# Reordering a retention layer across five engines and sharing a row's transfers between two issuing queues

## The chip, the cores and the metric

One Trainium2 chip, one of its cores. The time is the device time of one execution in microseconds (us); lower is better. The engines are named as in the profile: PE (TensorE, matmuls; PEld is its weight loads), DVE (VectorE), ACT (ScalarE), POOL (GpSimd) and SP (SyncE, which here issues transfers; SPq is its queue). PSUM is the memory that PE writes, eight banks of 512 f32 columns; SBUF is the working memory.

## The reference

Two decoder layers on x of 8 x 256 x 128 (2048 rows of 128), each with three residual parts: x + part(layernorm(x)). Layer 0 has a gated recurrent attention, a stabilized attention on a context and a mixture of eight experts with a shared one. Layer 1, in which the change lies, has

```python
# retention
q, v = x @ Wq.T, x @ Wv.T
state = scan(state_t = lam_h * state_{t-1} + v_t)         # along the row
y = layernorm(q * state) * ln_gamma + ln_beta
x = x + (y * silu(x @ Wg.T)) @ Wo.T
# cross-attention, 16 heads of 8
q, k, v = x_n @ Wq.T + bq, ctx @ Wk.T + bk, ctx @ Wv.T + bv
x = x + (softmax(q k.T) / sqrt(128) v) @ Wp.T + bp
```

and a feed-forward part with simulated quantization.

## The kernel before

The 2048 rows are worked in four chunks (NCH = 4) of 512 rows, each four tiles of 128 (TPC = 4), or in eight rows b of the batch of 256 tokens. Each engine has its own program, and semaphores order them: `wait_ge` stops an engine until a count is reached, and everything behind it on that engine waits too. The order of work on each engine is written out by hand.

**Shared expert and routed tiles (stage 3).** Behind the shared expert PE computes the cross-attention's values for all chunks (ctxT times Wv, L859), and DVE adds their bias (L1299) into v32. Then 46 routed tiles follow, each a turn of its rows (L873), four up and four down projections (L880, L888), with DVE copying the weights (L1318) and adding the bias, and POOL scattering the result to y_dram (L607).

**Retention (stage 4).** For a chunk: DVE adds the experts' results (`take_experts`, L2058) and takes the norm's statistics (`ln_stats`, L305), POOL the root (`ln_pool`, L356 and L358), DVE subtracts and scales (`ln_apply`, L326); PE turns the rows (L1592), ACT copies them out (L1834), PE projects v, q and the gate (L1601); DVE scans and multiplies (`retain`, L1945 and L1948), PE turns the result (`turn_y`, L1608), DVE takes its statistics (`inner_stats`, L1953), POOL the root (L1522), DVE subtracts and scales (`inner_apply`, L1964), PE turns it back (`turn_back`, L1616), DVE scales and shifts (L1973) and multiplies with the gate's silu of ACT (L1978), PE projects (`output`, L1624) and DVE adds to X (`add`, L1983). A loop over k runs these parts as a pipeline with a lag for each.

**Cross-attention (stage 5).** For a chunk the next norm (`norm_next`, `turn_x` L1634), then for a row b: `prep` projects q and k (L1648, L1649), ACT evacuates them with their bias (`take_qk`, L1845, one buffer qk_f), POOL splits each number into three bf16 parts (`split`, L1536 to L1542), SP stores the parts to DRAM (`store_parts`, L1464) and reads them back in twelve transfers, six for the queries (L1475) and six for the keys (L1476), into a stack of partitions (`stack`). POOL also adds the output bias to X (`bias`, L1528). Then PE's `first` (L1663) computes scores from which DVE takes maxima (L1987), these go through PE, ACT and a POOL transfer into the stack (L1547), and `second` (L1688), exp on ACT and `values` (L1699) follow. `first` runs 13 steps of eight a row ahead of `second`. The row b + 3 is evacuated in row b, so that its split, store and stack run under the steps between.

Of the kernel before, what the change touches and what calls it, by code (L numbers as in the profile page):

```python
# [26 lines left out]
def prog(nc, a, out):  # L27
# [12 lines left out]
    with ctx:  # L40
# [313 lines left out]
        def ln_pool(pool, s, c):  # L354
# [100 lines left out]
            "ve2_ready", "rstd2_ready", "yn_ready", "ynT_ps", "zlin_ready", "z_ready", "o_ps", "x_added", "y_in0", "y_in1", "y_in2", "y_in3", "y_added")})  # L455

        with nc.Block() as block:
# [1002 lines left out]
            def _(sp):  # L1460
# [5 lines left out]
                def stack(b):  # L1466
# [3 lines left out]
                    for par in range(HG):  # L1470
                        rows = parts_dram[b][:, :, ts(par, HROW), :].rearrange("n m (d g) t -> n m d (g t)", g=NG)
                        for lo, hi in RUNS:
# [31 lines left out]
            def _(pool):  # L1504
                ln_pool(pool, s4, 1)
# [9 lines left out]
                for c in range(NCH + 2):  # L1515
                    if 2 <= c < NCH:
                        ln_pool(pool, s4, c)
                    if c >= 2:
                        pool.wait_ge(s4["mv2_ready"], TPC * (c - 1))
                        pool.tensor_scalar(ve2[:], mv2[:, :, 1], EPS_LN, None, ALU.add).then_inc(s4["ve2_ready"], 1)  # L1520
                        pool.wait_ge(s4["ve2_ready"], c - 1)
                        pool.tensor_tensor(rstd2[:], ve2[:], ln_half[:], ALU.pow).then_inc(s4["rstd2_ready"], 1)  # L1522
# [57 lines left out]
            def _(pe):  # L1580
# [5 lines left out]
                def project(c):  # L1586
# [602 lines left out]
```

## Time and profile before

| what | value |
|---|---|
| runs shown | 723.53, 721.99, 718.96 us; median 721.99 |
| the profiled execution | 723.14 us, its span 721.4 us |
| busy share of the span | PE 69%, DVE 64%, ACT 38%, POOL 36% |
| mean granted clock of PE | 0.81 of 2.4 GHz |
| retention, 393 to 452 us | PE 34.5 us busy, DVE 39.9, ACT 6.2, POOL 13.4 |
| after it up to the first scores, 452 to 476 us | PE 8.3 us busy, DVE 11.3, POOL 15.4 |

The span runs from the first to the last instruction; the 1.7 us between it and the execution's time lie around it. A timeline row gives start and length in us, engine, line, operation, output and input; in brackets stands how long the engine was idle before it and what ended that. Granted clock 1.00 is 2.4 GHz and 0.50 is 1.2 GHz. A row of the table of stretches gives the stretch and its length, the busy us and the number of instructions of PE, PEld, DVE, ACT and POOL, the granted clock, the DMA engines' mean busy share and GB/s. Busy time is not a cost by itself: what counts in a stage is which wait ends last.

### The profile page before, as it was taken

What the parts mean: (1) busy time and instruction counts of PE and PEld (TensorE: products, weight loads), DVE (VectorE), ACT (ScalarE), POOL (GpSimd) and SP (SyncE); (2) the same over time, 40 slices, a digit from 0 to 9 for tenths busy, and PEclk for the clock granted to TensorE, in tenths of its full rate; (3) what the DMA queues carried; (4) which work ended last, traced back from release to release, by engine and by line L of the source; (5) the groups of instructions that cost most, each with busy time, mean ns of one, the idle gap of its engine ahead of it and who ended that gap; (6) DMA issues with size and microseconds to landing.
All of it is one profiled execution on the core that took longest, in us unless ns stands there. A gap on an engine that the chain in (4) does not pass through costs nothing. (4 is left out here: it accounts for less than half of the span.)

```text
span 721.4 us, 11228 instructions
## 1 busy us (share of the span) xinstructions
PE 499.8 (69%) x3597; PEld 347.9 (48%) x3597; DVE 459.6 (64%) x1111; ACT 276.4 (38%) x560; POOL 261.5 (36%) x319
## 2 busy tenths in 40 slices
PE   2289868779457789799999465246878787676007
PEld 1165557666235547799997224122333333232007
DVE  1193689996338775444574668477769695276994
ACT  1123400000458345265554100113657567436643
POOL 0620043454137737566456112642223211001910
PEclk9555989999869789999999657555989999979557
DMA  6490000000047031414211400222222210000001
GB/s 163 114 168 2 0 1 0 0 0 1 3 147 204 2 124 53 122 49 130 93 35 34 117 0 0 76 75 70 69 70 68 81 34 3 1 0 1 0 0 58
DMA packets 47119, 39.14 MB, mean 54 GB/s; under 512 B 5894, under 2 KB 41930, under 8 KB 47066
## 3 DMA queue, kind: packets, MB, share of 16 engines
q1 hardware_dynamic: 44058, 33.14, 17.2%
q0 software_dynamic: 3008, 5.34, 2.3%
q8 instruction: 28, 0.46, 0.3%
q14 instruction: 25, 0.20, 0.1%
HBM read 24.68 MB, written 12.53 MB: 52 GB/s over the span
## 5 line engine op out<-in xcount | busy, mean ns | idle before, releaser
L1987 DVE TENSOR_REDUCE neg_max<-PS 128x4 f32<-128x1024 f32 x64 | 76.4, 1221 | 26.2 <-PE PS L1663 25.6
L1851 ACT ACTIVATE pt<-PS 128x1024 f32<-128x1024 f32 x64 | 65.5, 1024 | 46.1 <-PE PS L1688 45.9
L500 POOL TENSOR_TENSOR qs<-state,qT 128x1024 f32<-128x1024 f32 x16 | 38.0, 2388 | 89.2 <-DVE state L1120 72.2
L1038 ACT ACTIVATE hid<-PS,b1T 128x128 f32<-128x128 f32 x184 | 52.3, 368 | 36.8 <-PE PS L880 36.8
L607 POOL DMA_INDIRECT y_dram<-hid,xs x46 | 45.2, 984 | 38.9 <-DVE hid L1329 34.6
L1120 DVE TENSOR_TENSOR_SCAN state<-rhoT,upd 128x256 f32<-128x256 f32 x64 | 54.8, 916 | 1.2
L880 PE MATMUL PS<-hid 128*128 128x128 f32 x368 | 51.0, 283 | 3.2 <-DVE hid L1320 3.1
L688 PE MATMUL PS<-wo_rep,qs 128*128 128x128 f32 x256 | 38.1, 320 | 19.2 <-POOL qs L500 19.2
L888 PE MATMUL PS<-w2a,hid 128*128 x368 | 48.9, 276 | 1.3 <-ACT hid L1038 1.3
L880 PEld LDWEIGHTS PS<-hid 128*128 128x128 f32 x368 | 45.7, 195 | 4.1 <-DVE hid L1320 3.8
L688 PEld LDWEIGHTS PS<-wo_rep,qs 128*128 128x128 f32 x256 | 36.8, 233 | 22.3 <-issue 22.3
L888 PEld LDWEIGHTS PS<-w2a,hid 128*128 128x128 f32 x368 | 44.8, 192 | 1.8 <-issue 1.8
L1699 PE MATMUL PS<-pt,v 128*32 128x256 f32 x512 | 44.0, 420 | 1.1 <-ACT avT L1857 0.6
L326 DVE TENSOR_SCALAR xnw<-X,mv,rstd 128x128 f32<-128x128 f32 x76 | 25.9, 406 | 26.2 <-POOL rstd L358 20.1
L1663 PE MATMUL PS<-k_st,q_st 61*128 61x256 bf16 x256 | 29.4, 318 | 18.1 <-DMA k_st<-parts_dram 10.2
L941 ACT COPY xnT<-PS 128x512 f32 x4 | 2.3, 585 | 101.8 <-PE PS L714 101.8
L580 POOL DMA_INDIRECT xs_dram<-wq_pair,pos_u x32 | 31.5, 985 | 19.1 <-DVE pos_u L1267 9.4
L356 POOL TENSOR_SCALAR ve<-mv 128x4 f32<-128x4 f32 x24 | 6.2, 258 | 80.9 <-DVE mv L308 80.7
L1688 PE MATMUL PS<-q_st,k_st 64*128 64x256 bf16 x256 | 26.9, 290 | 11.2 <-ACT pt L1851 8.3
L1318 DVE COPY hid<-w1a 128x512 f32 x46 | 20.2, 439 | 19.7 <-issue 12.8
L1547 POOL DMA_DIRECT2D q_st<-max_rows x16 | 9.5, 597 | 58.8 <-ACT max_rows L1863 58.8
L677 PE MATMUL PS<-xnT,wk_rep 128*128 (+1 forms) x128 | 29.1, 380 | 1.5 <-DVE upd L1114 1.5
(345 smaller groups left out, 1131.0 us busy)
## 6 DMA issues: line engine op xcount, KB each, us to landing
max_bc<-max_dram SPq DMA_DIRECT2D x8, 512.0 KB, 3.9
xs_dram<-pad_rows SPq DMA_DIRECT2D x4, 774.0 KB, 14.5
parts_dram<-qk_parts SPq DMA_DIRECT2D x8, 384.0 KB, 3.3
w2a<-in_L_ffn_We SPq DMA_DIRECT2D x8, 256.0 KB, 5.5
w1a<-in_L_ffn_We SPq DMA_DIRECT2D x1, 2048.0 KB, 9.1
xs<-xs_dram SPq DMA_DIRECT2D x2, 774.0 KB, 8.6
q_st<-parts_dram SPq DMA_DIRECT2D x16, 96.0 KB
k_st<-parts_dram SPq DMA_DIRECT2D x16, 96.0 KB
```

Source lines behind the costliest of these rows:

```text
L500: pool.tensor_tensor(qs[g][:], state[g][:], qT[:, ds(b * T, T)].unsqueeze(1).broadcast_to([P, HALF, T]), ALU.mult).then_inc(s1[f"qs{g}"], 1)
L580: pool.indirect_dma_start(xs_dram[:, :], bass.IndirectOffsetOnAxis(pos_u[:, k, n:n + 1], 0), xr[:, n, :], None).then_inc(s3[f"sent{g}_{j}" ...
L607: pool.indirect_dma_start(y_dram[:, :], bass.IndirectOffsetOnAxis(rows, 0), y_buf[i % NY][:], None).then_inc(s3[f"y_out{i % NY}"], 16)
L688: t = pe.matmul(PS[:, 4 + n, 0:D], qs[k // HALF][:, k % HALF, ts(n, P)], wo_rep[:, k, :], start=(k == 0), stop=(k == DK - 1))
L880: t = pe.matmul(PS[:, i % 2, ts(k, P)], w1s[i % 2][:, k, :], xsT[i % 2], start=True, stop=True)
L888: t = pe.matmul(PS[:, 4 + i % 2, 0:D], hid2[i % 2][:, k, :], w2f[:, ds(off + k * D, D)], start=(k == 0), stop=(k == IC - 1))
L1038: act.activation(hid2[i % 2][:, k, :], PS[:, i % 2, ts(k, P)], ACT.Silu, bias=b1T[:, ds(now + k, 1)]).then_inc(s3["t_hid"], 1)
L1120: dve.tensor_tensor_scan(state[g][:, k, :], rhoT[:, cols], upd[g][:, k, :], 0.0, ALU.mult, ALU.add).then_inc(s1[f"scan{g}"], 1)
L1663: t = pe.matmul(PS[:, 2 * (f % 2) + h, ts(n, T)], q_st[b % NST][rows, g, ts(n, P)], k_st[b % NST][rows, g, :], start=True, stop=True)
L1699: t = pe.matmul(PS[32 * j:32 * j + 32, 6, ts(G % 2, T)], v32[:, b * TPB + m, 4 * u + j, :], pt[(2 * G + j // 2) % NPB][:, j % 2, m, :], st ...
L1851: act.activation(pt[n % NPB][:], PS[:, 4:6, :].rearrange("p h (n t) -> p h n t", t=T), ACT.Exp).then_inc(s5["exp_ready"], 1)
L1987: dve.tensor_reduce(neg_max[:, :, :, g].rearrange("p n h -> p h n"), PS[:, ts(f % 2, HG), :].rearrange("p h (n t) -> p h n t", t=T), axis= ...
```

## The change

The value projection with its bias leaves stage 3 and comes into retention: PE adds the bias by a second matmul from a lane of ones, and ACT copies the result into v32. ACT takes over the subtract-and-scale of chunks 1 to 3 (`apply_rows`) and of the inner norm (`inner_apply`) in the form scale times x plus a number that POOL prepares (nb, nb2: minus mean times root), and the scale and shift ahead of the gate (`scale_back`). The lagged loops of PE, ACT, DVE and POOL become written-out orders. In POOL the splits of rows 0 to 2 stand ahead of the four bias sums. ACT issues the key transfers of row 0 (`k_stack`), SP those of the queries. The diff without its lists of semaphore names and buffers:

```diff
-for c in range(NCH):
-    if c >= 2:
-        pe.wait_ge(s2["v_ready"], c - 1)
-    else:
-        pe.wait_ge(s3["hid_ready"], IC * NCH)
-    for j in range(TPC):
-        t = pe.matmul(PS[:, 2 + c % 2, ts(j, P)], ctxT[:, ts(c * TPC + j, P)], WT["L1_xattn_Wv"], start=True, stop=True)
-    t.then_inc(s2["v_ps"], 1)
...
-for c in range(NCH):
-    dve.wait_ge(s2["v_ps"], c + 1)
-    bias = xv_bias[:].unsqueeze(1).broadcast_to([P, TPC, D]).rearrange("p n (h d) -> p n h d", d=DK)
-    for j in range(TPC):
-        t = dve.tensor_tensor(v32[:, c * TPC + j, :, 0:DK], PS[:, 2 + c % 2, ts(j, P)].rearrange("p (h d) -> p h d", d=DK),
-                              bias[:, j], ALU.add)
-    t.then_inc(s2["v_ready"], 1)
...
+            if b:
+                sp.dma_start(k_st[b % NST][to].rearrange("r g t -> r (g t)"), rows[1, KP[lo]:KP[hi - 1] + 1]).then_inc(s5[f"stack_in{b % NST}"], 16)
...
+def shift_rows(c):
+    if c == 1:
+        for i in range(NY):
+            pool.wait_ge(s3[f"y_out{i}"], 16 * ((NTI - 1 - i) // NY + 1))
+    ln_pool(pool, s4, c)
+    pool.tensor_tensor(nb[c % 2][:], mv[c % 2][:, :, 0], rstd[c % 2][:], ALU.mult).then_inc(s4["nb_step"], 1)
+    pool.wait_ge(s4["nb_step"], 2 * c - 1)
+    pool.tensor_scalar(nb[c % 2][:], nb[c % 2][:], -1.0, None, ALU.mult).then_inc(s4["nb_step"], 1)
+
+def inner_root(c):
+    pool.wait_ge(s4["mv2_ready"], TPC * (c + 1))
+    pool.tensor_scalar(ve2[:], mv2[:, :, 1], EPS_LN, None, ALU.add).then_inc(s4["ve2_ready"], 1)
+    pool.wait_ge(s4["ve2_ready"], c + 1)
+    if c:
+        pool.wait_ge(s4["yn_ready"], TPC * c)
+    pool.tensor_tensor(rstd2[:], ve2[:], ln_half[:], ALU.pow).then_inc(s4["rstd2_ready"], 1)
+    pool.wait_ge(s4["rstd2_ready"], c + 1)
+    pool.tensor_tensor(nb2[:], mv2[:, :, 0], rstd2[:], ALU.mult).then_inc(s4["nb2_step"], 1)
+    pool.wait_ge(s4["nb2_step"], 2 * c + 1)
+    pool.tensor_scalar(nb2[:], nb2[:], -1.0, None, ALU.mult).then_inc(s4["nb2_step"], 1)
...
+inner_root(0)
+shift_rows(2)
+shift_rows(3)
+inner_root(1)
+inner_root(2)
...
 ln_pool(pool, s5, 0)
+inner_root(3)
 ln_pool(pool, s5, 1)
 split(0)
+ln_pool(pool, s5, 2)
 split(1)
-bias(0)
-ln_pool(pool, s5, 2)
-bias(1)
 ln_pool(pool, s5, 3)
-bias(2)
-bias(3)
 split(2)
+for c in range(NCH):
+    bias(c)
...
+def project(c):
     pe.wait_ge(s4["xnT_ready"], c + 1)
     if c:
         pe.wait_ge(s4["y_ready"], c)
-        pe.wait_ge(s4["gate_ready"], c)
     for bank, n in ((2, "v"), (1, "q"), (3, "g")):
+        if c and n == "g":
+            pe.wait_ge(s4["gate_ready"], c)
         pe.matmul(PS[:, bank, :], WT["L1_attn_W" + n], xnT[:, ts(c, CH)], start=True, stop=True).then_inc(s4["proj_ps"], 1)
+
+def project_v(c):
+    if c:
+        pe.wait_ge(s4["v_ready"], c)
+    for j in range(TPC):
+        pe.matmul(PS[:, 7, ts(j, P)], ctxT[:, ts(c * TPC + j, P)], WT["L1_xattn_Wv"], start=True, stop=False)
+        t = pe.matmul(PS[:, 7, ts(j, P)], ones_lane[:], xv_bias[0:1, :], start=False, stop=True)
+    t.then_inc(s4["v_ps"], 1)
...
+turn_rows(0)
+project(0)
+turn_y(0)
+project_v(0)
+turn_rows(1)
+project(1)
+project_v(1)
+turn_back(0)
+turn_y(1)
+project_v(2)
+turn_rows(2)
+project(2)
+turn_rows(3)
+turn_back(1)
+turn_y(2)
+output(0)
+project(3)
+for h in range(2):
+    pe.sem_inc(s5[f"xn_free{h}"], 1)
+turn_back(2)
+turn_y(3)
+output(1)
+project_v(3)
+pe.wait_ge(s4["v_ready"], NCH)
+turn_x(s5, 0)
+output(2)
+prep(0)
+turn_back(3)
+prep(1)
+output(3)
 turn_x(s5, 1)
...
+def apply_rows(c):
+    h = c % 2
...
+    for j in range(TPC):
+        act.activation(xnw[h][:, j, :], X[:, TPC * c + j, :], ACT.Identity, scale=rstd[h][:, j:j + 1], bias=nb[h][:, j:j + 1]).then_inc(s4[f"xn_ready{h}"], 1)
...
+def inner_apply(c):
...
+    for j in range(TPC):
+        act.activation(yn[c % 2][:, j, :], PS[:, 4, ts(j, P)], ACT.Identity, scale=rstd2[:, j:j + 1], bias=nb2[:, j:j + 1]).then_inc(s4["yn_ready"], 1)
...
+def scale_back(c):
...
+    act.activation(z_lin[:], PS[:, 5, :], ACT.Identity, scale=ret_par[:, 1:2], bias=ret_par[:, 2:3]).then_inc(s4["zlin_ready"], 1)
...
+turned_rows(0)
+gate_silu(0)
+apply_rows(1)
+take_v(0)
+turned_rows(1)
+gate_silu(1)
+take_v(1)
+inner_apply(0)
+scale_back(0)
+take_v(2)
+apply_rows(2)
+turned_rows(2)
+apply_rows(3)
+inner_apply(1)
+gate_silu(2)
+turned_rows(3)
+scale_back(1)
+inner_apply(2)
+gate_silu(3)
+scale_back(2)
+take_v(3)
...
-for c in range(NCH):
-    act.wait_ge(s5["xT_ps"], c + 1)
-    act.copy(xnT[:, ts(c, CH)], PS[:, 0, :]).then_inc(s5["xnT_ready"], 1)
-    if c < 3:
-        take_qk(c)
+def k_stack(b):
+    act.wait_ge(s5["parts_out"], 16 * (b + 1))
...
+            act.dma_start(k_st[b % NST][to].rearrange("r g t -> r (g t)"), rows[1, KP[lo]:KP[hi - 1] + 1]).then_inc(s5[f"stack_in{b % NST}"], 16)
+
+turned_s5(0)
+inner_apply(3)
+take_qk(0)
+scale_back(3)
+turned_s5(1)
+take_qk(1)
+k_stack(0)
+turned_s5(2)
+take_qk(2)
+turned_s5(3)
...
+retain(0)
+inner_stats(0)
+retain(1)
+take_experts(2)
+ln_stats(dve, s4, 2)
+take_experts(3)
+ln_stats(dve, s4, 3)
+gate(0)
+inner_stats(1)
+retain(2)
+inner_stats(2)
+gate(1)
+add(0)
+retain(3)
+next_stats(0)
+inner_stats(3)
+ln_apply(dve, s5, 0)
+gate(2)
+add(1)
+next_stats(1)
+add(2)
+gate(3)
+ln_apply(dve, s5, 1)
+add(3)
```

## Rows read from the trace of the kernel before

**Rows 1.** The table of stretches, retention (columns are told under time and profile).

```profile
393.00:452.00 59.00, 34.48 (x108) 19.95 (x107) 39.86 (x137) 6.15 (x11) 13.35 (x23) 0.70 0.16 38
```

**Rows 2.** Timelines of PE and DVE where the shared expert ends.

```profile
292.00 4.09 PE L859 MATMUL PS<-wT,ctxT 128*128 128x128 f32 x32
...
299.36 1.50 PE L880 MATMUL PS<-hid 128*128 128x128 f32 x8 [2.94 <-DVE hid L1320]
...
292.20 0.69 DVE L1211 TENSOR_TENSOR X<-PS,X 128x512 f32<-128x512 f32 x1 [2.88 <-PE PS L813]
...
296.93 0.17 DVE L1303 TENSOR_SCALAR wgt<-wgt 128x16 f32<-128x16 f32 x1
```

**Rows 3.** SP's timeline there, and the DMA issues (KB, us to landing).

```profile
288.73 1.81 SPq L480 DMA_DIRECT2D xs<-xs_dram  x3
...
xs<-xs_dram SPq DMA_DIRECT2D x1, 193.5 KB, 3.2
```

**Rows 4.** Timelines of DVE and POOL, start and end of retention's path.

```profile
397.69 0.69 DVE L1948 TENSOR_TENSOR yT<-PS,ret 128x512 f32<-128x512 f32 x1
...
452.14 0.61 POOL L1536 CAST qk_parts<-qk_f 128x512 bf16<-128x512 f32 x1
```

**Rows 5.** SP's timeline, first and last stack transfers of rows 0 to 2.

```profile
458.49 0.79 SPq L1475 DMA_DIRECT2D q_st<-parts_dram  x1
...
465.56 0.29 SPq L1476 DMA_DIRECT2D k_st<-parts_dram  x1
...
473.69 0.71 SPq L1475 DMA_DIRECT2D q_st<-parts_dram  x1
...
488.47 0.71 SPq L1475 DMA_DIRECT2D q_st<-parts_dram  x1
```

**Rows 6.** PE's timeline, the first scores of rows 0 and 2.

```profile
476.09 1.04 PE L1663 MATMUL PS<-k_st,q_st 61*128 61x256 bf16 x8 [1.07 <-ACT xnT L1875]
...
502.59 0.61 PE L1663 MATMUL PS<-k_st,q_st 61*128 61x256 bf16 x4 [2.48 <-DMA k_st<-parts_dram]
```

**Rows 7.** The table of stretches, 469 to 470.

```profile
469.00:470.00 1.00, 1.00 (x4) 0.67 (x4) 0.97 (x6) 0.00 (x0) 0.00 (x0) 0.50 0.12 49
```

**Rows 8.** PE's timeline in retention.

```profile
392.53 0.60 PE L1592 MATMUL PS<-ident,xnw 128*128 128x128 f32 x4
393.86 2.84 PE L1601 MATMUL PS<-xnT,wT 128*128 128x512 f32 x6 [0.73 <-ACT xnT L1834]
...
427.49 5.49 PE L1601 MATMUL PS<-xnT,wT 128*128 128x512 f32 x6 [0.67 <-ACT xnT L1834]
...
433.83 1.06 PE L1624 MATMUL PS<-wT,zT 128*128 128x128 f32 x8
...
449.05 1.22 PE L1648 MATMUL PS<-xnT,xwq_w 128*128 128x256 f32 x2 [0.67 <-ACT xnT L1875]
```

**Rows 9.** ACT's timeline, one routed tile's four activations.

```profile
386.42 1.14 ACT L1038 ACTIVATE hid<-PS,b1T 128x128 f32<-128x128 f32 x4 [1.13 <-PE PS L880]
```

**Rows 10.** The groups by line (busy us, mean ns, idle before).

```profile
L964 ACT ACTIVATE coef<-max_bc,a_col 128x128 f32<-128x128 f32 x32 | 12.4, 389 | 0.0
...
L356 POOL TENSOR_SCALAR ve<-mv 128x4 f32<-128x4 f32 x24 | 6.2, 258 | 80.9 <-DVE mv L308 80.7
...
L1528 POOL TENSOR_TENSOR X<-X,xp_bias 128x512 f32<-128x512 f32 x4 | 5.0, 1262 | 1.1 <-DVE xnw L326 0.9
```

**Rows 11.** Timelines of DVE and POOL: inner statistics, late root, maxima's transfer.

```profile
433.60 0.89 DVE L1953 BATCH_NORM_STATS2 bn<-PS 128x6 f32<-128x128 f32 x4 [1.53 <-PE PS L1608]
...
436.37 1.37 DVE L1964 TENSOR_SCALAR yn<-PS,mv,rstd 128x128 f32<-128x128 f32 x4
...
466.75 2.16 DVE L326 TENSOR_SCALAR xnw<-X,mv,rstd 128x128 f32<-128x128 f32 x4 [8.86 <-POOL rstd L358]
...
488.70 1.36 POOL L1547 DMA_DIRECT2D q_st<-max_rows  x2 [9.81 <-ACT max_rows L1863]
```

**Rows 12.** The table of stretches, PE idle.

```profile
408.00:410.00 2.00, 0.00 (x0) 0.00 (x0) 1.93 (x13) 0.00 (x0) 0.38 (x2) 0.81 0.32 66
```

More of the change, by code:

```diff
@@ L602, in _ @@
                     if i == CLEAR_TILE:
-                        pool.wait_ge(s2["v_ready"], NCH)
                         clear(pool, used)
@@ L1446, in prog @@
             z_lin = loc("z_lin", [P, CH])
+            nb = [loc(f"nb{i}", [P, TPC]) for i in range(2)]; nb2 = loc("nb2", [P, TPC])
             bn2 = loc("bn2", [P, TPC, 6]); mv2 = loc("mv2", [P, TPC, 2]); ve2 = loc("ve2", [P, TPC]); rstd2 = loc("rstd2", [P, TPC])
@@ L1504, in _ @@
             def _(pool):
-                ln_pool(pool, s4, 1)
+                def shift_rows(c):
[17 more added lines that the diff above has]
+                    pool.tensor_scalar(nb2[:], nb2[:], -1.0, None, ALU.mult).then_inc(s4["nb2_step"], 1)
+                shift_rows(1)
                 for i in range(NY):
@@ L1513, in _ @@
                 pool.wait_ge(s6["consts"], 2)
[L1515 to L1522, printed above, removed]
+                inner_root(0)
[3 more added lines that the diff above has]
+                inner_root(2)
                 def bias(c):
@@ L1584, in _, with turn_rows @@
                 pe.sem_inc(s4["xn_free1"], 1)
-                def project(c):
+                def turn_rows(c):
                     h, p = c % 2, c // 2
@@ L1758, in step @@
                         turn_x(s6, LN6_TURN.index(n))
-                for k in range(NCH + 3):
-                    for lag, part in enumerate((project, turn_y, turn_back, output)):
-                        if 0 <= k - lag < NCH:
-                            part(k - lag)
-                    if k == NCH - 1:
-                        pe.wait_ge(s4["xnT_ready"], NCH)
-                        for h in range(2):
-                            pe.sem_inc(s5[f"xn_free{h}"], 1)
-                    if k == NCH + 1:
-                        turn_x(s5, 0)
-                        prep(0)
+                turn_rows(0)
[28 more added lines that the diff above has]
+                output(3)
                 turn_x(s5, 1)
-                prep(1)
                 turn_x(s5, 2)
@@ L1871, in turned @@
                     act.copy(oT[:], PS[:, 7, 0:T]).then_inc(s5["oT_ready"], 1)
-                for c in range(NCH):
-                    act.wait_ge(s5["xT_ps"], c + 1)
-                    act.copy(xnT[:, ts(c, CH)], PS[:, 0, :]).then_inc(s5["xnT_ready"], 1)
-                    if c < 3:
-                        take_qk(c)
+                def k_stack(b):
+                    act.wait_ge(s5["parts_out"], 16 * (b + 1))
+                    for par in range(HG):
+                        rows = parts_dram[b][:, :, ts(par, HROW), :].rearrange("n m (d g) t -> n m d (g t)", g=NG)
+                        for lo, hi in RUNS:
+                            to = slice(HROW * par + DK * lo, HROW * par + DK * hi)
+                            act.dma_start(k_st[b % NST][to].rearrange("r g t -> r (g t)"), rows[1, KP[lo]:KP[hi - 1] + 1]).then_inc(s5[f"stack_in{b % NST}"], 16)
[9 more added lines that the diff above has]
+                turned_s5(3)
                 max_row(0)
@@ L1951, in inner_stats @@
                     dve.wait_ge(s4["yT_ps"], c + 1)
+                    if c:
+                        dve.wait_ge(s4["nb2_step"], 2 * c)
+                        dve.wait_ge(s4["mv2_ready"], TPC * c)
                     for j in range(TPC):
@@ L1956, in inner_stats @@
                         dve.bn_aggr(mv2[:, j, :], bn2[:, j, :]).then_inc(s4["mv2_ready"], 1)
-                def inner_apply(c):
-                    i = c % 2
-                    dve.wait_ge(s4["rstd2_ready"], c + 1)
-                    if c >= 2:
-                        dve.wait_ge(s4["ynT_ps"], c - 1)
-                    for j in range(TPC):
-                        dve.tensor_scalar(yn[i][:, j, :], PS[:, 4, ts(j, P)], mv2[:, j, 0:1], rstd2[:, j:j + 1],
-                                          ALU.subtract, ALU.mult).then_inc(s4["yn_ready"], 1)
-                    dve.wait_ge(s4["yn_ready"], TPC * c + TPC)
                 def gate(c):
                     i = c % 2
-                    dve.wait_ge(s4["ynT_ps"], c + 1)
-                    if c:
-                        dve.wait_ge(s4["z_ready"], c)
-                    dve.tensor_scalar(z_lin[:], PS[:, 5, :], ret_par[:, 1:2], ret_par[:, 2:3], ALU.mult, ALU.add).then_inc(s4["zlin_ready"], 1)
                     dve.wait_ge(s4["zlin_ready"], c + 1)
@@ L2060, in take_experts, with next_stats @@
                         dve.wait_ge(s4["y_added"], (2 * c + k + 1) * TPC)
-                for k in range(NCH + 4):
-                    for lag, part, begin in ((1, retain, 0), (0, take_experts, 2), (0, lambda c: ln_stats(dve, s4, c), 2), (2, inner_stats, 0), (3, gate, 0),
-                                             (0, lambda c: ln_apply(dve, s4, c), 1), (2, inner_apply, 0), (4, add, 0)):
-                        if begin <= k - lag < NCH:
-                            part(k - lag)
-                    if k == NCH + 1:
-                        norm_next(0)
-                    if k == NCH + 2:
-                        norm_next(1)
+                def next_stats(c):
+                    dve.wait_ge(s4["x_added"], c + 1)
+                    ln_stats(dve, s5, c)
+                retain(0)
[22 more added lines that the diff above has]
+                add(3)
                 for c in range(2, NCH):
```

21 lines of the change are left out of this document (18 added, 3 removed).

## The prediction

> **What bounds the kernel now.** I read the page first: no engine is busy for more than 69% of the span, and the chain that ended last is spread over all engines and the DMA, so the time lies in waits between them. So I cut the span by stages. From 393 to 452 us, the retention layer, PE is busy for 34.5 of 59 us and DVE for 39.9 [rows 1]: they take turns. Then I read the timelines at the three places that the change touches.
>
> The first is the seam between the shared expert and the routed tiles. DVE's last addition ends at 292.89. It then adds the bias of the cross-attention's values, and only at 296.93 turns to the routing weights; the first tile's matmul starts at 299.36 [rows 2]. The tile's rows were issued at 288.73 and took 3.2 us, so they lay there at 291.9 [rows 3].
>
> The second is the retention layer. DVE ends the first chunk's retention at 398.38, and POOL starts the first row's split at 452.14 [rows 4]: 53.8 us for four chunks, on one path through PE, DVE, ScalarE and POOL.
>
> The third is what follows the split. SP issues row 0's stack from 458.49 to 465.85, row 1's from 473.69 and row 2's from 488.47 [rows 5], and PE waits for row 2 until 502.59 [rows 6]. The steps between are 15.2, 14.8 and 14.1 us, 44.1 together. They do not end with the issuing: 3 to 4 us after SP's last issue of row 0 the DMA share is still 0.12, two of sixteen engines' worth [rows 7], and SP goes on only at 473.69. The transfers of a few engines, not the issuing, end each step.
>
> **The change part by part.** All clock times are on the scale of the trace of before.
>
> *Seam.* 32 matmul passes (4.09 us) and 16 DVE additions leave it. What is left behind DVE's last addition is what ran from 296.93 to 299.36, 2.43 us [rows 2]; it would start at 292.93, so the first tile starts at 295.4 instead of 299.36: 3.9 us earlier. If the rows' transfer were the later one, nothing would be won; that is the other end, but they are there at 291.9 [rows 3]. I take 3.9.
>
> *Retention.* ScalarE takes over DVE's subtract-and-scale of three chunks, of the inner norm, and the scale and shift of the gate's input; POOL gets two small products for each norm; DVE's statistics move forward. In return the value projection comes in, on PE with its bias as a second matmul (16 passes a chunk), and ScalarE copies it out. I follow the written order of PE and ScalarE. Prices at the high clock: four transposes 0.60, three projections 2.84, output 1.06, PE's wait for a ScalarE copy 0.73 with its hops [rows 8]; values 16/32 of 4.09 = 2.05 [rows 2]; four 128-wide activations 1.14 [rows 9]; inner statistics and root, 433.60 to 436.37, 2.77 [rows 11]. No row shows POOL's two products; the nearest POOL operation on 128x4 takes 0.26 [rows 10], so with hops 0.6, between nothing (covered) and 1.0 (twice as long).
>
> From 398.4: turn of y(0), values(0), two copies 4.0; project(1), values(1), copy, inner apply(0) 6.7; two turns, values(2), copy, apply(2), turn, copy 6.5; project(2) and three turns 4.7; inner statistics(2), root, products, apply 4.6 (output(0) and project(3), 3.9, lie under it); two turns, output(1), values(3), copy 5.0; turn of the next norm and output(2) 1.8; then projection, evacuation and hop to the split as in the trace, 449.05 to 452.14, 3.1 [rows 4, 8]. The sum is 36.4: the split starts at 434.8, 17.3 us earlier.
>
> Behind waiting instructions: ScalarE takes values(2) ahead of apply(2), so the chunk's rows wait there for PE; that wait is in the sum. If ScalarE's activations run unpipelined, 0.39 each [rows 10], a group takes 1.56 instead of 1.14, and three groups lie on the path: 1.2 us more.
>
> These are prices at 2.4 GHz. The trace has both levels in this stage (mean 0.70 [rows 1]): project(3) took 5.49 where the first took 2.84, and the output right behind it ran at the short price again [rows 8]; with PE idle from 408 to 410 the clock fell, mean 0.81 [rows 12]. The new order leaves PE no gap on the path over 2 us. Bounds: no low stretch, 0; low throughout, 22.0 us (all PE work on the path once more) and 2.9 because output(0) and project(3) then outlast their cover, 24.9. I take one set of three projections at the low level, 5.49 - 2.84 = 2.65: nearer the lower end, because a PE that was kept busy came back to the high level in these rows. So the split starts at 437.4, 14.7 us earlier.
>
> *Splits ahead of bias sums.* In the trace DVE waits 8.86 us for the third chunk's root, which stands on POOL behind the second split and the first bias sum [rows 11]. The new order takes this away and puts the four sums (1.26 each, 5.0 together [rows 10]) behind the third split, where POOL waits 9.81 us for the row maxima anyway [rows 11]. What it frees is the last turn ahead of the first scores, at 476.09 [rows 6]; but then the stacks are late next, and their pace stays. I count nothing, in gain and in cost; without the 9.81 us of cover the sums would cost 5.0.
>
> *Key transfers on ScalarE.* Six of row 0's twelve DMAs leave SP. No row shows ScalarE issuing; SP's cost 0.29 to 0.79 each [rows 5], so six take some 3.5 us beside SP's 3.7, where SP alone took 7.4. The gain lies between nothing (the same engines are at work all through) and 3.6 (all the issue time saved). The tail after the last issue is nearest to the first: I take 0.6. ScalarE is held from the store's landing for some 3.5 us; behind it stand the copies of chunks 2 and 3, which the first scores need only once row 0 has landed, some 13 us after that.
>
> The Trainium skill, "DMA: Bandwidth & Descriptors", section "Issuing engines are not separate DMA queues", says that transfers issued by SP, ScalarE and GpSimd run on the same 16 engines and interleave, so that issuing from several saves only the sequencer's issuing time. It speaks against this part: by it the sum keeps a small gain, and without it 3.6 us or more could be had. No row of this trace shows ScalarE's queue.
>
> *Sum.* Row 2's stack, and with it the steps behind it, moves by 14.7 + 0.6 = 15.3; with the seam, 19.2. Behind 502.59 each later row hangs on projection, split, store and stack as before, so all of it moves. The profiled execution took 723.14 us; 723.14 - 19.2 = 703.9. It lay 1.15 above the median of the runs shown (721.99), inside their spread. I predict 704.
>
> **The rivals.**
> *Low clock* (the other side). The value matmuls stand between PE's waits, and the clock stays at 1.2 GHz throughout the stage. For: the mean was 0.70 there [rows 1]. Against: DVE's norms, for which PE stood idle, are computed ahead now. At 24.9 us the split starts at 459.7, 7.6 us later than before; less 3.9 and 0.6 the time is 726.2, slower than before. It decides from 17.3 + 3.9 + 0.6 = 21.8 us of loss on. Half of it, 12.4, gives 713.7.
>
> *Parallel issue pays in full.* Row 0 lands 3.6 us sooner instead of 0.6: 700.9. For: issuing takes half of the 15.2 us step [rows 5]. Against: the tail after it [rows 7]. If the second queue also used other engines, half of the remaining tail of 7.8 us would go too, 3.9 more: 697.
>
> *The reorder brings nothing.* ScalarE, which serves in order, becomes the stage's bound: its waits for PE add as much as DVE's work leaves. Then only the seam is left: 719.2. For: it takes four kinds of work more. Against: at the prices above this is some 18 us of ScalarE work on a path of 36.
>
> **How the numbers follow.** Forecast (clock mostly high, stacks at the old pace) 0.63, own range 699 to 710; parallel issue pays 0.10, down to 697; clock low for about half 0.13, around 714; only the seam 0.06; low throughout 0.08. The bounds of the unknown costs (0 to 2.65 for a low stretch, 1.2 for ScalarE, 0 to 3.6 for the issue) lie inside. 696 to 714 leaves out the last two cases and the upper half of the third, 0.20. One per cent, 7.2 us, is about what a measurement of this kernel can tell from no change. Below 714.8: 0.63 + 0.10 + 0.11 = 0.84. Within one per cent: 0.06, 0.02 of the half-low case and half of the low one, 0.12. Above 729: 0.04.
>
> **What would show it.** The first tile's matmul 2.5 us behind the shared expert's last addition (6.5 before); from the first chunk's retention to the first split 37 to 41 us (53.8); a granted clock above 0.85 in that stage; row 1's first stack issue 14 to 15 us behind row 0's, with a DMA share of 0.12 ahead of it; the first scores waiting for the stack, not for ScalarE. It is wrong if PE's four transposes there mostly take twice 0.60, if ScalarE's wait for values(2) exceeds 4 us, or if row 1 follows row 0 by 12 us or less.

## The result and the profile after

The changed kernel takes 0.991 of the time of the one before (95% interval 0.989 to 0.993; medians 717.3 and 723.2 us over 20 runs each): 0.9% or about 6 us faster, where 704 was forecast, and outside the range of 696 to 714. Both profiled executions belong to these runs: 723.14 us with a span of 721.4 before, 714.75 us with a span of 713.0 after.

Of the 8.4 us between the two spans 4.6 lie ahead of the change: the last shared addition ends at 288.28 instead of 292.89. In the profiles of the experiments below, which all share the code up to there, it ends anywhere from 286.9 to 294.2, so this is spread between executions. What follows is therefore told in stretches, each from one event to the next.

| stretch (us) | before | after | forecast of the difference | difference |
|---|---|---|---|---|
| last shared addition to the end of the first chunk's retention | 105.5 | 101.7 | -3.9 | -3.8 |
| to the start of the first split | 53.8 | 50.7 | -14.7 | -3.0 |
| to the scores of row 2 | 50.5 | 51.2 | -0.6 | +0.8 |
| to the end of the span | 218.8 | 221.0 | 0 | +2.2 |

The four differences and the 4.6 us ahead of them make the 8.4. The seam came near its forecast, the retention did not. From the first split to the end, the last two lines, the kernels of the experiments took 267.7 to 271.5 us, the kernel before 269.3 and the changed one 272.3 in its profile, with nearly the same code: that difference is taken for spread too. So the question is the second line.

The seam, timelines of DVE and PE of the changed kernel (answers to [rows 2]): the tile's matmul starts 2.44 us behind the addition's end, 288.28.

```profile
287.59 0.69 DVE L1202 TENSOR_TENSOR X<-PS,X 128x512 f32<-128x512 f32 x1 [2.88 <-PE PS L812]
288.20 0.17 DVE L1287 TENSOR_SCALAR wgt<-wgt 128x16 f32<-128x16 f32 x1
...
290.72 1.16 PE L871 MATMUL PS<-hid 128*128 128x128 f32 x8 [1.16 <-DVE hid L1304]
```

The table of stretches in retention (answers to [rows 1]), first the whole of it, then three of 3 us around the first group of value passes:

```profile
390.00:441.00 51.00, 41.65 (x160) 27.39 (x161) 24.91 (x100) 20.00 (x45) 14.61 (x32) 0.73 0.15 37
...
391.00:394.00 3.00, 3.00 (x16) 2.15 (x17) 1.04 (x8) 0.49 (x3) 1.51 (x4) 1.00 0.78 217
394.00:397.00 3.00, 2.33 (x7) 1.05 (x6) 0.00 (x0) 1.07 (x2) 0.20 (x1) 0.57 0.48 102
397.00:400.00 3.00, 3.00 (x5) 1.33 (x4) 2.25 (x5) 0.00 (x0) 0.00 (x0) 0.50 0.49 102
```

DVE is relieved as planned, 24.9 us busy instead of 39.9, and PE is now busy for 41.7 of 51 us. But the granted clock is 0.73, and it fell to 0.50 right behind a stretch in which PE was busy for 3.00 of 3.00 us. PE's timeline there (answers to [rows 8]); the first chunk's retention ended at 390.02, and L1613 and L1614 are the value matmul and its bias. An f32 matmul stands there as two passes (x2), so a chunk's four value matmuls and four bias matmuls are 16:

```profile
390.57 0.39 PE L1613 MATMUL PS<-wT,ctxT 128*128 128x128 f32 x2
390.89 0.48 PE L1614 MATMUL PS<-xv_bias,ones_lane 1*128 1x128 f32 x2
...
393.80 0.66 PE L1595 MATMUL PS<-ident,xnw 128*128 128x128 f32 x4
395.13 5.49 PE L1607 MATMUL PS<-xnT,wT 128*128 128x512 f32 x6 [0.67 <-ACT xnT L1877]
...
406.13 1.11 PE L1630 MATMUL PS<-ident,yn 128*128 128x128 f32 x4 [2.08 <-ACT yn L1890]
...
407.89 0.63 PE L1613 MATMUL PS<-wT,ctxT 128*128 128x128 f32 x2
...
415.81 1.11 PE L1595 MATMUL PS<-ident,xnw 128*128 128x128 f32 x4 [2.22 <-ACT xnw L1869]
417.59 4.87 PE L1607 MATMUL PS<-xnT,wT 128*128 128x512 f32 x6 [0.67 <-ACT xnT L1877]
...
424.10 1.06 PE L1638 MATMUL PS<-wT,zT 128*128 128x128 f32 x8
...
429.58 0.66 PE L1630 MATMUL PS<-ident,yn 128*128 128x128 f32 x4 [1.85 <-ACT yn L1890]
...
435.38 1.12 PE L1648 MATMUL PS<-ident,xnw 128*128 128x128 f32 x4 [0.68 <-ACT v L1873]
...
438.63 0.67 PE L1662 MATMUL PS<-xnT,xwq_w 128*128 128x256 f32 x2
```

The first chunk's 16 value passes run from 390.57 to 393.80, 3.23 us or 0.20 us a pass, at the high level. Behind them project(1) takes 5.49 us, the price of 1.2 GHz. The third chunk's passes, at the low level, run from 407.89 until 413.6. ScalarE's timeline shows who waits for them (5.56 us), with the third chunk's rows behind:

```profile
413.62 0.58 ACT L1873 COPY v<-PS 128x512 f32<-128x512 f32 x1 [5.56 <-PE PS L1614]
414.11 1.65 ACT L1869 ACTIVATE xnw<-X,nb,rstd 128x128 f32<-128x128 f32 x4
```

The stacks, timelines of SP, ScalarE's queue and PE (answers to [rows 5, 6]): the first split starts at 440.75 on POOL.

```profile
447.51 3.91 SPq L1460 DMA_DIRECT2D q_st<-parts_dram  x6
447.51 4.77 ACTq L1963 DMA_DIRECT2D k_st<-parts_dram  x6
452.46 0.40 SPq L1449 DMA_DIRECT2D parts_dram<-qk_parts  x1
462.77 0.72 SPq L1460 DMA_DIRECT2D q_st<-parts_dram  x1
...
462.09 1.03 PE L1677 MATMUL PS<-k_st,q_st 61*128 61x256 bf16 x8 [4.49 <-DMA k_st<-parts_dram]
...
491.99 0.61 PE L1677 MATMUL PS<-k_st,q_st 61*128 61x256 bf16 x4 [2.96 <-DMA k_st<-parts_dram]
```

Row 0's twelve transfers are issued by 452.3, side by side; row 1's first issue still comes 15.26 us behind row 0's (15.20 before). PE waits for the stack at each of the three rows.

### The profile page after: what moved, and what is told of

The parts are those of the page before. It is cut to its first block and busy times, and to the rows that moved or that the text cites. A ratio compares the mean times of both kernels' runs of the same rounds, so it can differ in the third digit from the quotient of the medians.

```text
span 713.0 us, 11296 instructions
## 1 busy us (share of the span) xinstructions
PE 504.0 (71%) x3629; PEld 351.0 (49%) x3629; DVE 444.7 (62%) x1063; ACT 292.0 (41%) x596; POOL 265.3 (37%) x333
## 5 line engine op out<-in xcount | busy, mean ns | idle before, releaser
L606 POOL DMA_INDIRECT y_dram<-hid,xs x46 | 45.2, 982 | 36.4 <-DVE hid L1313 31.9
L932 ACT COPY xnT<-PS 128x512 f32 x4 | 2.3, 585 | 101.7 <-PE PS L713 101.7
L326 DVE TENSOR_SCALAR xnw<-X,mv,rstd 128x128 f32<-128x128 f32 x64 | 22.7, 422 | 15.6 <-POOL rstd L358 9.3
L1302 DVE COPY hid<-w1a 128x512 f32 x46 | 20.2, 439 | 19.1 <-issue 10.3
L356 POOL TENSOR_SCALAR ve<-mv 128x4 f32<-128x4 f32 x24 | 6.3, 263 | 67.2 <-DVE mv L308 65.5
```

The lines of the kernel that those rows point to most:

```text
L606: pool.indirect_dma_start(y_dram[:, :], bass.IndirectOffsetOnAxis(rows, 0), y_buf[i % NY][:], None).then_inc(s3[f"y_out{i % NY}"], 16)
```

## The experiments

Each kernel is the changed one with the edit shown, unless it says otherwise, and is compared with the kernel before on the same chip. "The stretch" is that from the end of the first chunk's retention to the first split (53.8 us before, 50.7 in the changed kernel). A ratio is worth 7.2 us for each 0.010.

**The values: are they the cause?** One kernel leaves their bias passes out of retention, one the values altogether.

```diff
-pe.matmul(PS[:, 7, ts(j, P)], ctxT[:, ts(c * TPC + j, P)], WT["L1_xattn_Wv"], start=True, stop=False)
-t = pe.matmul(PS[:, 7, ts(j, P)], ones_lane[:], xv_bias[0:1, :], start=False, stop=True)
+t = pe.matmul(PS[:, 7, ts(j, P)], ctxT[:, ts(c * TPC + j, P)], WT["L1_xattn_Wv"], start=True, stop=True)
```

> The value projection loses its bias: the eight one-row matmul passes of a chunk are left out, so the bias is missing from the values. In the changed kernel a chunk took 3.3 us at the high clock (16 passes at 0.21) and 5.7 at the low one. Theory A (the one-row passes are dear, and the granted clock falls behind them): a chunk takes about 1.0 to 1.3 us, the granted clock between the first chunk's retention and the first split rises from 0.73 to over 0.85, and the stretch falls from 50.7 to 36 to 41 us; the time is 9 to 14 us below the changed kernel's. Theory B (the clock falls because PE waits for ScalarE, whatever the passes are): only the passes' own time is won, the clock stays at 0.70 to 0.78, the stretch takes 42 to 45 us.

Ratio 0.971 (0.966 to 0.976). The stretch took 34.0 us at a clock of 0.95. PE's timeline:

```profile
391.12 1.06 PE L1613 MATMUL PS<-wT,ctxT 128*128 128x128 f32 x8
392.02 0.64 PE L1595 MATMUL PS<-ident,xnw 128*128 128x128 f32 x4
393.34 2.84 PE L1607 MATMUL PS<-xnT,wT 128*128 128x512 f32 x6 [0.69 <-ACT xnT L1876]
```

A chunk's values take 0.9 us, and project(1) behind them runs at the high level. Theory A, and by more than it had said: 16.7 us of the stretch hang on the eight bias passes of each chunk, whose own time at 0.20 us a pass would be 6.5.

```diff
+for c in range(NCH):
...
+        t = pe.matmul(PS[:, 2 + c % 2, ts(j, P)], ctxT[:, ts(c * TPC + j, P)], WT["L1_xattn_Wv"], start=True, stop=True)
...
-project_v(0)
...
-take_v(0)
...
```

> The change without its move of the values: PE computes them behind the shared expert and DVE adds the bias there, as before; all else as changed. Theory A (the value passes hold up the retention and lower the clock): the seam takes 6.5 us again instead of 2.4, and the stretch from the first chunk's retention to the first split takes 28 to 36 us instead of 50.7, at a clock over 0.8; the time is 10 us or more below the changed kernel's. Theory B (ScalarE, serving in order, is the bound): the stretch takes 44 us or more and the time is within 3 us of the changed kernel's.

Ratio 0.981 (0.975 to 0.986). From the last shared addition to the first retention it took 105.3 us, the seam's cost back again; the stretch took 35.9 us at 0.81. That is Theory A for the stretch, at its upper end, and Theory B, ScalarE as the bound, falls. The time gained less than Theory A said: its median of 706.5 us is 10.8 below the changed kernel's, but the kernel before ran at 720.3 beside it instead of 723.2, and by the ratios it is 0.010, some 7 us. Without the values the reordered stretch is 17.9 us shorter than before; with them, as changed, 3.0.

**One row, or sixteen passes?** The same passes, the same result, but 128 rows in the bias matmul, the identity times the bias broadcast to all lanes:

```diff
-t = pe.matmul(PS[:, 7, ts(j, P)], ones_lane[:], xv_bias[0:1, :], start=False, stop=True)
+t = pe.matmul(PS[:, 7, ts(j, P)], ident[:], xv_bias[:], start=False, stop=True)
```

> The same number of passes and the same result, but the bias matmul has 128 rows (identity times the bias broadcast to all lanes) instead of one. Theory A1 (what is dear is that the pass has one row): a chunk takes about 2.05 us (16 passes at 0.128), the granted clock of the stretch is over 0.85 and the stretch takes 38 to 43 us instead of 50.7. Theory A2 (what is dear is the second accumulation onto the same columns): a chunk still takes 3.3 us, but the clock may rise. Theory B (waits set the clock): clock 0.70 to 0.78, stretch 46 to 51 us.

Ratio 0.979 (0.975 to 0.983), 704.8 us, stretch 39.8 us, clock 0.87. PE's timeline of it, its first retention ending at 395.71:

```profile
396.26 0.39 PE L1613 MATMUL PS<-wT,ctxT 128*128 128x128 f32 x2
396.49 0.39 PE L1614 MATMUL PS<-xv_bias,ident 128*128 128x128 f32 x2
...
398.05 0.60 PE L1595 MATMUL PS<-ident,xnw 128*128 128x128 f32 x4
399.38 2.84 PE L1607 MATMUL PS<-xnT,wT 128*128 128x512 f32 x6 [0.73 <-ACT xnT L1877]
...
412.83 0.88 PE L1595 MATMUL PS<-ident,xnw 128*128 128x128 f32 x4 [2.22 <-ACT xnw L1869]
414.38 5.49 PE L1607 MATMUL PS<-xnT,wT 128*128 128x512 f32 x6 [0.68 <-ACT xnT L1877]
```

Sixteen passes take 1.79 us, 0.112 each, and project(1) behind them 2.84. So A1 holds for both halves, duration and clock, and A2 falls: these passes accumulate onto the same columns too. One set of projections, project(2) behind a wait of 2.22 us, still runs at the low level.

**Does one group bring the clock down by itself?** Here the base is the full-lane kernel with the third chunk's rows taken ahead (below). In the first, chunk 0 alone gets one-row passes; in the second, chunk 0 keeps 128 rows but gets 14 more passes, so that the group is as long.

```diff
-t = pe.matmul(PS[:, 7, ts(j, P)], ident[:], xv_bias[:], start=False, stop=True)
+row = (ident[:], xv_bias[:]) if c else (ones_lane[:], xv_bias[0:1, :])
+t = pe.matmul(PS[:, 7, ts(j, P)], *row, start=False, stop=True)
```

> The full-lane version with the third chunk's rows ahead, but chunk 0's bias passes have one row again, the other three chunks' keep 128. At this place the granted clock was 1.00 without them and PE had no wait over 1.55 us ahead. If one-row passes by themselves bring the clock down: chunk 0's values take 3.3 us instead of 1.79, the clock falls to 0.50 behind them and project(1) takes about 5.5 us instead of 2.84; the stretch takes 37.5 to 40 us instead of 34.4. If the clock falls only together with waits of PE: project(1) stays at 2.84 and the stretch is at most 36.

```diff
 t = pe.matmul(PS[:, 7, ts(j, P)], ident[:], xv_bias[:], start=False, stop=True)
+for n in range(2 if j < 3 else 1) if c == 0 else ():
+    t = pe.matmul(PS[:, 6, ts(n, P)], ident[:], xv_bias[:], start=True, stop=True)
```

> The same version, chunk 0's bias on 128 rows, and behind it seven further 128-row matmuls (14 passes) into a PSUM bank that nothing reads then, so that this group takes about 3.35 us, as long as the one with one-row passes. If it is the row count that counts: the clock stays at 1.00, project(1) takes 2.84 us, the stretch 35.5 to 36.5 us. If it is the length of the group, or where project(1) falls in time: project(1) takes over 4 us here too.

The table of stretches over the group and the projections behind it, then project(1) in PE's timeline, of the kernel with one-row passes in chunk 0:

```profile
396.00:399.00 3.00, 3.00 (x17) 2.15 (x16) 2.73 (x14) 0.83 (x3) 1.25 (x2) 1.00 0.88 260
399.00:402.00 3.00, 2.33 (x8) 1.29 (x8) 1.96 (x11) 1.17 (x2) 1.74 (x5) 0.59 0.49 102
402.00:405.00 3.00, 3.00 (x4) 1.11 (x4) 1.63 (x3) 0.00 (x0) 0.90 (x3) 0.50 0.49 103
...
400.74 5.49 PE L1607 MATMUL PS<-xnT,wT 128*128 128x512 f32 x6 [0.68 <-ACT xnT L1878]
```

and the same of the kernel with the long group of 128 rows:

```profile
391.00:394.00 3.00, 3.00 (x29) 3.00 (x29) 2.42 (x13) 1.13 (x3) 1.14 (x4) 1.00 0.93 288
394.00:397.00 3.00, 2.27 (x15) 1.56 (x14) 2.26 (x12) 1.07 (x2) 1.74 (x5) 1.00 0.50 107
397.00:400.00 3.00, 3.00 (x17) 2.04 (x16) 2.82 (x7) 0.60 (x1) 1.20 (x3) 1.00 0.42 86
...
395.98 2.84 PE L1607 MATMUL PS<-xnT,wT 128*128 128x512 f32 x6 [0.73 <-ACT xnT L1879]
```

Both groups take 3.2 to 3.4 us, in both PE counts as busy throughout, ahead of both it had waited 1.5 us for DVE. Behind the one the clock falls and project(1) takes 5.49 us; behind the other it stays and takes 2.84. The stretches were 37.3 and 34.5 us, each a little under what was expected (34.4 without either edit; the second's values of chunk 2 ran at the high level, which made up for the 14 passes). The ratios, 0.968 (0.961 to 0.975) and 0.963 (0.956 to 0.970), overlap, so the reading rests on the profiles. The others agree: of the thirteen reordered kernels profiled, the five with one-row passes in chunk 0 all took 5.18 to 5.49 us for project(1), and seven of the eight without them took 2.84; the exception, 4.54, comes below. The two groups differ in more than rows: in nearly the same time one has 16 passes and the other 30. Whether the clock follows the single row or the slower sequence of passes that comes with it, no run separates.

**What is left of the low clock.** Full-lane passes as above, and DVE takes the third chunk's expert sum and statistics ahead of the second chunk's retention, ScalarE its rows ahead of the gate's input:

```diff
+apply_rows(2)
 scale_back(0)
 take_v(2)
-apply_rows(2)
...
-retain(1)
 take_experts(2)
 ln_stats(dve, s4, 2)
+retain(1)
```

> The full-lane bias pass (stretch 39.8 us, granted clock 0.87 with low stretches behind PE's waits of 2.09 and 2.22 us) plus the same move of the third chunk's expert sum, statistics and rows ahead. If what is left of the low clock comes from these waits: the wait of 2.22 us goes, project(2) takes 2.84 us instead of 5.49, the clock is over 0.92 and the stretch 34 to 37 us, the ratio 0.970 to 0.976. If it does not come from them: project(2) still takes over 5 us and the stretch stays above 37.5.

Ratio 0.970 (0.966 to 0.974), 699.6 us, stretch 34.4 us at 0.95. The wait of 2.22 us is gone, and project(2) runs at the high level:

```profile
410.28 0.60 PE L1595 MATMUL PS<-ident,xnw 128*128 128x128 f32 x4
411.61 2.84 PE L1607 MATMUL PS<-xnT,wT 128*128 128x512 f32 x6 [0.73 <-ACT xnT L1877]
```

So the low stretch left in the full-lane kernel went together with PE's wait for the third chunk's rows.

**Versions without bias passes.** DVE adds the bias while it moves chunks 0 to 2 out of PSUM, chunk 3 keeps a full-lane pass, and chunks 0 and 3 move into PE's waits:

```diff
+project_v(0)
 turn_y(0)
-project_v(0)
...
+project_v(3)
 turn_back(2)
 turn_y(3)
 output(1)
-project_v(3)
...
+def add_v(c):
+    dve.wait_ge(s4["v_ps"], c + 1)
...
+    dve.tensor_tensor(v32[:, ts(c, TPC), :, 0:DK], PS[:, 7, :].rearrange("p (n h d) -> p n h d", n=TPC, d=DK), bias, ALU.add).then_inc(s4["v_ready"], 1)
```

> A version that keeps the result and drops the one-row passes: DVE adds the bias of chunks 0 to 2 while it moves them out of PSUM, chunk 3 gets its bias by a 128-row pass, and the value matmuls of chunks 0 and 3 stand in PE's waits of 1.55 us (ahead of the turn of y(0)) and 1.86 us (ahead of the third turn back). With the values' copies off ScalarE and its waits covered: the stretch from the first chunk's retention to the first split takes 30 to 33 us (34.0 with the bias left out, 39.8 with full-lane passes), clock over 0.9, the time 0.965 to 0.973 of the kernel before. Rival: DVE becomes the bound of the stage, the stretch takes 35 us or more and the ratio is 0.975 or above.

Ratio 0.974 (0.970 to 0.979), stretch 36.0 us at 0.95: the stretch is the rival's, the ratio lies between the two. PE waited 1.30 us for DVE's values of chunk 1, as the rival has it, but also for ScalarE, which took chunk 3's values ahead of the inner norm and waited 4.84 us for them:

```profile
421.07 0.59 ACT L1874 COPY v<-PS 128x512 f32<-128x512 f32 x1 [4.84 <-PE PS L1615]
421.56 1.51 ACT L1891 ACTIVATE yn<-PS,nb,rstd 128x128 f32<-128x128 f32 x4
```

The next kernel mends this, on top of that edit, and takes the third chunk's rows ahead on DVE and ScalarE, as above.

```diff
-take_v(3)
 inner_apply(2)
+take_v(3)
```

> The version with the values' bias on DVE, and three moves against the waits left there (stretch 36.0 us, PE waiting 2.05 us for the third chunk's rows and 2.09 us for the third inner norm): DVE takes the third chunk's expert sum and statistics ahead of the second chunk's retention, ScalarE applies those rows ahead of scaling the first gate's input, and takes chunk 3's values behind the inner norm. If these waits hold up the path: project(2) starts 3 to 4 us sooner after the first retention (14.6 us there) and at the high clock, the stretch takes 29 to 32 us, the ratio 0.962 to 0.970. Rival: DVE, with the retention of chunk 1 later, takes it back: 34 to 36 us and the ratio stays at 0.973 to 0.977.

Ratio 0.969 (0.964 to 0.974), stretch 34.1 us, above the 29 to 32 expected. project(2) starts 12.5 us behind the first retention, 2.1 sooner, not 3 to 4; project(1) ran partly at the low level in this profile (4.54 us), with no one-row pass in the kernel; why is not known. The ratio is the one expected, the stretch the rival's. It is no better than the simpler full-lane version, whose interval it shares.

**The parts forecast at nearly nothing.** Keys on SP again:

```diff
-if b:
-    sp.dma_start(k_st[b % NST][to].rearrange("r g t -> r (g t)"), rows[1, KP[lo]:KP[hi - 1] + 1]).then_inc(s5[f"stack_in{b % NST}"], 16)
+sp.dma_start(k_st[b % NST][to].rearrange("r g t -> r (g t)"), rows[1, KP[lo]:KP[hi - 1] + 1]).then_inc(s5[f"stack_in{b % NST}"], 16)
...
-k_stack(0)
```

> The change with all twelve stack transfers of row 0 issued by SP again. If the transfers set the step: row 1's first stack issue stays 15.0 to 15.6 us behind row 0's, the scores of row 2 start within 1 us of the changed kernel's, the time within 1 us. If parallel issue does pay: row 1's issue comes 17 to 19 us behind row 0's and the time is 2 to 4 us above the changed kernel's.

Ratio 0.996 (0.992 to 0.999), where the changed kernel has 0.991 (0.989 to 0.993). The medians are the same, 717.6 us and 717.3, but the kernel before ran at 720.3 beside this one and at 723.2 beside the other: by the ratios the keys on ScalarE could be worth some 3 us, by the medians nothing, so the time does not decide. SP's timeline, row 0's first issue, row 1's store and first issue:

```profile
454.46 0.80 SPq L1460 DMA_DIRECT2D q_st<-parts_dram  x1
...
462.45 0.39 SPq L1449 DMA_DIRECT2D parts_dram<-qk_parts  x1
469.79 0.71 SPq L1460 DMA_DIRECT2D q_st<-parts_dram  x1
```

The step is 15.33 us, as expected if the transfers set it. SP's store now waits until all twelve are issued, 8 us behind the first instead of 5, and lands no later: 7.3 us after its issue, instead of 10.3.

Bias sums between the splits again:

```diff
 split(1)
+bias(0)
 ln_pool(pool, s5, 3)
+bias(1)
+bias(2)
+bias(3)
 split(2)
-for c in range(NCH):
-    bias(c)
```

> The change with the bias sums between the splits again (split 1, bias 0, root, bias 1 to 3, split 2). If the order is worth nothing because the stack transfers set the pace: row 2's store still waits for SP, the scores of row 2 start at the same distance from the first split (51.2 us, within 1), the time within 1 us of the changed kernel's. If the order pays: 3 to 5 us slower, as the third split ends 5 us later and row 2 with it.

Ratio 0.992 (0.988 to 0.996). Row 2's scores start 51.36 us behind the first split, against 51.24: the order is worth nothing that shows.

Then the stores of rows 1 and 2 on ScalarE's queue, all stack transfers on SP:

```diff
+def store_parts(b):
+    act.wait_ge(s5["parts_ready"], b + 1)
+    act.dma_start(parts_dram[b].rearrange("n m p t -> p (n m) t"), parts[b % 2][:]).then_inc(s5[f"parts_act{b}"], 16)
...
-k_stack(0)
+store_parts(1)
 turned_s5(2)
 take_qk(2)
 turned_s5(3)
+store_parts(2)
```

> The change with all stack transfers on SP and the stores of rows 1 and 2 issued by ScalarE instead. In the changed kernel row 1's store took 10.3 us from its issue to SP's next issue and row 2's 7.7, where row 0's took 2.6. Theory A (a store stands in SP's queue behind the stack transfers ahead of it): with a queue of their own the stores land in 3 to 5 us, row 1's first stack issue follows row 0's by 8 to 11 us instead of 15.3, the scores of row 2 start 4 to 9 us sooner relative to the first split (51.2 us), and the time is 3 to 7 us below the changed kernel's. Theory B (the DMA engines themselves are the limit, whichever queue is used): the store's own packets still wait, the step stays at 14 to 15.5 us and the time within 1 us.

Ratio 0.994 (0.991 to 0.998). ScalarE's and SP's timelines:

```profile
454.48 0.38 ACTq L1967 DMA_DIRECT2D parts_dram<-qk_parts  x1
...
464.70 0.70 SPq L1460 DMA_DIRECT2D q_st<-parts_dram  x1
...
462.83 0.37 ACTq L1967 DMA_DIRECT2D parts_dram<-qk_parts  x1
...
472.03 0.70 SPq L1460 DMA_DIRECT2D q_st<-parts_dram  x1
```

From a queue of its own row 1's store still took 10.2 us until SP could go on. Row 2's lay under SP's issuing, so that row 2's first issue came 7.3 us behind row 1's instead of 15; the time did not follow, and PE's next wait for a stack is row 3's, 67.0 us behind the first split, where the changed kernel has the same scores at 67.2 without a wait. Theory B for row 1's step and for the time, and a warning that row 2 is not the last in the chain.

With the values on DVE as well:

> Both edits together: the bias of the values on DVE, and the stores of rows 1 and 2 on ScalarE's queue, all stack transfers on SP. If both theories hold the two gains add: about 20 us from the first and 3 to 7 from the second, a ratio of 0.955 to 0.968. If the queue brings nothing, the time equals that with the values on DVE within 1.5 us.

Ratio 0.976 (0.972 to 0.981) against 0.974 without the stores moved: no gain.

## Why the prediction was wrong

**Seam: right.** 3.9 us forecast, 3.8 measured, the first tile 2.44 us behind the addition (2.43 taken). That the two agree to 0.1 is in part luck: the experiments with the same seam took 101.4 to 103.6 us for the stretch from the addition to the first retention, a gain of 1.9 to 4.1.

**Retention: wrong, in one term.** The step that failed is "values 16/32 of 4.09 = 2.05". The row it came from, [rows 2], has passes of 128 rows; half of the new ones have a single row, and the forecast gave them the same price, without a bound. They take 3.23 us a chunk at the high level, and the clock falls behind them, which no term held: "one set of three projections at the low level" was drawn from rows in which PE had waited. The table sets the prediction's own terms beside the distances between the starts of the named work in PE's and POOL's timelines, from the end of the first retention on (390.02, 395.13, 406.13 and so on above for the changed kernel). "Hop" is the time from one engine's end to the next engine's start.

| term of the path (us) | forecast, high clock | changed | full-lane passes | and rows ahead |
|---|---|---|---|---|
| turn, values(0), two copies: to project(1) | 4.0 | 5.1 | 3.7 | 3.7 |
| project(1), values(1), copy, apply: to turn back(0) | 6.7 | 11.0 | 6.7 | 6.7 |
| turns, values(2), rows(2), copy: to project(2) | 6.5 | 11.5 | 8.3 | 5.7 |
| project(2), three turns: to output(0) | 4.7 | 6.5 | 7.2 | 4.5 |
| inner statistics, root, apply: to turn back(2) | 4.6 | 5.5 | 5.5 | 5.5 |
| turns, output(1), values(3), copy: to the next turn | 5.0 | 5.8 | 4.5 | 4.5 |
| next turn, output(2): to the projection | 1.8 | 3.3 | 1.9 | 1.9 |
| projection, evacuation, hop: to the split | 3.1 | 2.1 | 2.1 | 2.1 |
| sum | 36.4 | 50.7 | 39.8 | 34.4 |

With 128 rows in the bias passes the stretch takes 39.8 us, inside the 37 to 41 forecast, and the kernel 0.979. So of the 14.3 us above the high-clock sum 10.9 are the one-row passes', by these two profiles; the ratios of all runs, 0.991 and 0.979, make it some 8.7. About 5.8 of the 10.9 are their length, an estimate from 3.23 - 1.79 a chunk, four times, at the high level; the rest, 5.1, is the lower clock. The other 3.4 us are a net: the third and fourth terms, with PE's wait for the third chunk's rows and one set of projections at the low level, took 4.3 more than the sum has, the inner norm 0.9 more and the others 1.7 less, 1.0 of it because the last term's 3.1 came from a row at the low level (1.22 us for two passes, [rows 8]). The forecast had 2.65 for the low set.

**The low clock** was a rival, with the value matmuls between PE's waits as its reason, and its half-way case gave 713.7. The low level was there (0.73 over the stretch), but the main reason was another: with full-lane passes at the same places the mean is 0.87, and one group of one-row passes brings the clock down though PE had no gap in it. Its waits have a part as well: the kernel without the values ran at the low level behind PE's waits of 2.08 and 3.60 us, with a mean of 0.81. That 713.7 lies near the profiled 714.75 us is luck. Two of the marks set showed it: ScalarE's wait for values(2) exceeded 4 us (5.56), and the clock stayed under 0.85. The transposes ran at both prices, 0.60 to 0.66 and 1.06 to 1.12.

**The reorder brings nothing** was the rival whose 719.2 us lies nearest to the median of 717.3. Its reason, ScalarE as the bound, does not hold: without the values the reordered stretch took 35.9 us, with ScalarE's other work in the same order.

**ScalarE's activations** took 1.48 to 1.65 us for four, where the sum has 1.14. The three groups on the path (1.51, 1.65 and 1.50) took 1.24 more than summed; the bound for them was 1.2.

**Splits ahead of the bias sums: right,** nothing to be seen in either direction. **Key transfers: right in kind.** Row 2's scores start 51.2 us behind the split with ScalarE's help and 51.9 without; the 0.6 agrees, but the kernels with the same code there differ by more (50.5 to 51.6), so no gain is shown. ScalarE's six took 4.77 us to issue, not 3.5, and row 1's first issue came 15.26 us behind row 0's, just outside the 14 to 15 named. The Trainium skill, "DMA: Bandwidth & Descriptors", section "Issuing engines are not separate DMA queues", has transfers issued by ScalarE, SyncE and GpSimd share the same 16 engines. The runs with the keys and with the stores moved agree, with 15.3 against 15.3 us a row and 10.2 against 10.3 us for a store.

**The rest moves along: right.** The split's start decides: from it to the end it takes 267.7 to 272.3 us in all kernels.

## What to carry to other kernels

Price a pass by a row of its own shape, also in the number of rows: a bias folded into a matmul as one row looked like a small addition here and cost some 9 to 11 us more than the same bias on all 128 rows, for which the identity and the broadcast bias were already there. When a stretch on PE is slow, look at the granted clock right behind each group of instructions, not only behind waits. The change with both mends, full-lane passes and the third chunk's rows taken ahead, took 0.970 (0.966 to 0.974) of the kernel before.

## What the runs showed of the hardware

A one-row f32 pass, in turn with a 128-row one, takes 0.20 us where passes of 128 rows take 0.112 each. It is not the weight load by itself: here are the changed kernel's and the full-lane kernel's loads of the bias pass, from the view of one line (min/median/max in ns).

```profile
L1614 PEld LDWEIGHTS PS<-xv_bias,ones_lane x32: 181/184/333, 390.9 to 434.3; 1*128 1x128 f32 x32
```

```profile
L1614 PEld LDWEIGHTS PS<-xv_bias,ident x32: 191/192/333, 396.4 to 430.5; 128*128 128x128 f32 x32
```

The Trainium skill, "TensorE: Matmul & The Clock Gate", section "LDWEIGHTS (loading the stationary operand)", says that the load's time goes by columns and not by rows; 184 against 192 ns agrees. The Trainium skill, "TensorE: Matmul & The Clock Gate", section "Why this matters for your kernels", has a single matmul of 32 rows take as long as one of 128; for passes of one row in turn with passes of 128 the measurement is another, 0.20 against 0.112 us, and it decides. What differs in the traces is where the loads stand: in the full-lane kernel the first bias pass's load starts at 396.38, 0.11 us ahead of its matmul and 0.12 behind the start of the value matmul, in the changed kernel at 390.89, together with its matmul and 0.32 behind the value matmul's start. Weight loads are busy for 2.15 of 3 us in the one-row stretch and for all 3 in the long full-lane one. So the loads run less under the matmul before; why they do, no run shows.

The clock can fall while PE counts as busy throughout: 3.00 of 3.00 us of one-row and 128-row passes in turn, at 2.4 GHz, and 1.2 GHz behind it. And the same wait did not always have the same effect: PE waited 2.08 us for ScalarE's inner norm both in the kernel with the long group, where the clock stayed at 1.00 over the whole stretch, and in the one without it, where the passes of chunk 2 behind it ran at the low level for some 3 us. What separates the two was not tried.
